# Attention scores of two heads: from one shared 96-row contraction to one 64-row half of the array for each head

## The edit

Each head of the pair now has its 48 rows on a half of the partitions: head 0 from partition 0, head 1 from partition 64, for queries and keys alike, and two rows for the shift lie behind each. So the key rows need no zeros and half as much memory, and a matmul contracts over 48 or 50 rows instead of 96 or 100. The two blocks of the maxima go into one tile of two banks and are issued one behind the other at the head of the unit; one reduction over 128 x 2 x 512 takes both heads' maxima, and one wait per unit guards both banks. `scoresT` moves up from behind the miscellaneous products to directly behind the maxima's blocks.

```diff
 ROWS = len(Q_PART) * HD
-ROWS_ALL = 2 * ROWS
-ROWS_M = ROWS_ALL + 4
+ROW_TILE = 64
+ROWS_M = ROWS + 2
...
-        scores = [ctx.enter_context(nc.psum_tensor(f"scores{n}", [P, S], F32)) for n in range(2)]
+        scores = ctx.enter_context(nc.psum_tensor("scores", [P, 2, S], F32))
...
-        k_rows = [sb(f"k_rows{n}", [P, H, S], BF16) for n in range(2)]
+        k_rows = [sb(f"k_rows{n}", [P, PAIRS, S], BF16) for n in range(2)]
...
                 for hp in range(2):
-                    h = 2 * pair + hp
-                    last = nc.tensor.matmul(scoresT[s % 2][:, hp, :], k_rows[b.buf][0:ROWS_M, h, kt * P:(kt + 1) * P],
-                                            q_rows[b.buf][0:ROWS_M, pair, :], start=True, stop=True)
+                    r = ROW_TILE * hp
+                    last = nc.tensor.matmul(scoresT[s % 2][:, hp, :], k_rows[b.buf][r:r + ROWS_M, pair, kt * P:(kt + 1) * P],
+                                            q_rows[b.buf][r:r + ROWS_M, pair, :], start=True, stop=True)
                 last.then_inc(sm["scoresT_ready"], 1)
 
-            def max_unit(b, u, hp):
+            def max_unit(b, u):
...
-                    wait(pe, sm["max_done"], b, 2 * UNITS, 2 * u - 1 + hp)
-                nc.tensor.matmul(max_bank(b, u, hp), q_rows[b.buf][0:ROWS_ALL, pair, qt * P:(qt + 1) * P],
-                                 k_rows[b.buf][0:ROWS_ALL, 2 * pair + hp, :], start=True, stop=True
-                                 ).then_inc(sm["scores_ready"], 1)
+                    wait(pe, sm["max_done"], b, UNITS, u)
+                for hp in range(2):
+                    r = ROW_TILE * hp
+                    last = nc.tensor.matmul(max_banks(b, u)[:, hp, :], q_rows[b.buf][r:r + ROWS, pair, qt * P:(qt + 1) * P],
+                                            k_rows[b.buf][r:r + ROWS, pair, :], start=True, stop=True)
+                last.then_inc(sm["scores_ready"], 1)
...
                 for s in range(UNITS):
                     if units_of_max(i, s):
-                        max_unit(*units_of_max(i, s), 0)
+                        max_unit(*units_of_max(i, s))
+                    if has(i, "attend"):
+                        score_unit(i, s)
 
                     late = s % 16 == LAG
                     if step_of(i, s) and not late:
                         sum_step(*step_of(i, s))
-                    if units_of_max(i, s):
-                        max_unit(*units_of_max(i, s), 1)
...
-                    if has(i, "attend"):
-                        score_unit(i, s)
...
-                        for hp in range(2):
-                            wait(dve, sm["scores_ready"], b, 2 * UNITS, 2 * u + hp + 1)
-                            nc.vector.tensor_reduce(neg_max[:, 2 * (u // T) + hp, u % T:u % T + 1], max_bank(b, u, hp),
-                                                    AX_X, ALU.max, negate=True).then_inc(sm["max_done"], 1)
+                        wait(dve, sm["scores_ready"], b, UNITS, u + 1)
+                        nc.vector.tensor_reduce(neg_max[:, 2 * (u // T):2 * (u // T) + 2, u % T], max_banks(b, u)[:, :, :],
+                                                AX_X, ALU.max, negate=True).then_inc(sm["max_done"], 1)
```

More of the change, by code:

```diff
@@ L132, in build @@
         exponents = sb("exponents", [P, 3, T])
-        one_rows = sb("one_rows", [4, 2, S], BF16)
+        one_rows = sb("one_rows", [2, PAIRS, S], BF16)
         w_nat = sb("w_nat", [P, 3, D])
@@ L196, in build @@
         o_sb = sb("o_sb", [P, T, D])
-        names = """weights_in ff_in consts_set ident_set ident_made ones_made one_rows_set one_rows_made one_rows_in
-            k_zeroed values_zeroed w_transposed w_copied bv_done abs_done abs_summed thr_done neg_done
+        names = """weights_in ff_in consts_set ident_set ident_made ones_made one_rows_made one_rows_in
+            values_zeroed w_transposed w_copied bv_done abs_done abs_summed thr_done neg_done
             tern_done diff_done ternary_done ffT_done ffT_copied""".split()
@@ L251, in early, with max_banks @@
             return b.reg is None and b.offset == 0 and u < LEAD
-        def max_bank(b, u, hp):
-            return scoresT[1][:, hp, :] if early(b, u) and u % 2 else scores[hp][:, :]
+        def max_banks(b, u):
+            return scoresT[1] if early(b, u) and u % 2 else scores
         def step_of(turn, s):
@@ L278, in _ @@
             for n in range(2):
-                for pair in range(PAIRS):
-                    sp.dma_start(k_rows[n][ROWS_ALL:ROWS_M, 2 * pair:2 * pair + 2, :], one_rows[:, :, :]
-                                 ).then_inc(sm["one_rows_in"], DMA)
+                for hp in range(2):
+                    r = ROW_TILE * hp + ROWS
+                    sp.dma_start(k_rows[n][r:r + 2, :, :], one_rows[:, :, :]).then_inc(sm["one_rows_in"], DMA)
             def shift_out(b, g):
@@ L290, in shift_out @@
                 for hp in range(2):
-                    r = ROWS_ALL + 2 * hp
+                    r = ROW_TILE * hp + ROWS
                     sp.dma_start(q_rows[b.buf][r:r + 2, 4 * g:4 * g + 4, :],
@@ L334, in body @@
                     wait(sp, sm["scoresT_ready"], i, UNITS, UNITS, setup)
-                    if prep.reg is None and prep.offset < 2:
-                        sp.wait_ge(sm["k_zeroed"], prep.offset + 1)
                     for which, rows in ((0, q_rows), (1, k_rows)):
                         for hp in range(2):
[L339 to L342, removed]
+                            sp.dma_start(rows[prep.buf][ROW_TILE * hp:ROW_TILE * hp + ROWS, :, :],
                                          part_dram[which].rearrange("(r hp) k q -> hp k r q", hp=2)[hp]
@@ L385, in score_unit @@
                     pe.wait_ge(sm["ffT_copied"], 1)
-                    pe.wait_ge(sm["one_rows_in"], DMA * 2 * PAIRS)
-                    wait(pe, sm["max_done"], b, 2 * UNITS, 2 * LEAD)
+                    pe.wait_ge(sm["one_rows_in"], DMA * 4)
+                    wait(pe, sm["max_done"], b, UNITS, LEAD)
                 if s % 16 == 0:
@@ L391, in score_unit @@
                 for hp in range(2):
-                    h = 2 * pair + hp
-                    last = nc.tensor.matmul(scoresT[s % 2][:, hp, :], k_rows[b.buf][0:ROWS_M, h, kt * P:(kt + 1) * P],
-                                            q_rows[b.buf][0:ROWS_M, pair, :], start=True, stop=True)
+                    r = ROW_TILE * hp
+                    last = nc.tensor.matmul(scoresT[s % 2][:, hp, :], k_rows[b.buf][r:r + ROWS_M, pair, kt * P:(kt + 1) * P],
+                                            q_rows[b.buf][r:r + ROWS_M, pair, :], start=True, stop=True)
                 last.then_inc(sm["scoresT_ready"], 1)
-            def max_unit(b, u, hp):
+            def max_unit(b, u):
                 pair, qt = u // T, u % T
-                if u == 0 and hp == 0:
+                if u == 0:
                     wait(pe, sm["rows_loaded"], b, 4 * DMA, 4 * DMA)
                 if early(b, u):
-                    if u == 1 and hp == 0:
+                    if u == 1:
                         pe.wait_ge(sm["ffT_copied"], 1)
-                    wait(pe, sm["max_done"], b, 2 * UNITS, 2 * u - 3 + hp)
+                    wait(pe, sm["max_done"], b, UNITS, u - 1)
                 else:
-                    wait(pe, sm["max_done"], b, 2 * UNITS, 2 * u - 1 + hp)
-                nc.tensor.matmul(max_bank(b, u, hp), q_rows[b.buf][0:ROWS_ALL, pair, qt * P:(qt + 1) * P],
-                                 k_rows[b.buf][0:ROWS_ALL, 2 * pair + hp, :], start=True, stop=True
-                                 ).then_inc(sm["scores_ready"], 1)
+                    wait(pe, sm["max_done"], b, UNITS, u)
+                for hp in range(2):
+                    r = ROW_TILE * hp
+                    last = nc.tensor.matmul(max_banks(b, u)[:, hp, :], q_rows[b.buf][r:r + ROWS, pair, qt * P:(qt + 1) * P],
+                                            k_rows[b.buf][r:r + ROWS, pair, :], start=True, stop=True)
+                last.then_inc(sm["scores_ready"], 1)
             def sum_step(b, w, half):
@@ L679, in _ @@
         def _(dve):
-            def setup_rows():
-                for n in range(2):
-                    nc.vector.memset(k_rows[n][0:ROWS_ALL, :, :].bitcast(F32), 0.0).then_inc(sm["k_zeroed"], 1)
             def setup_ff():
@@ L746, in split_shift @@
             def split_shift(b, g):
-                wait(dve, sm["max_done"], b, 2 * UNITS, UNITS * (g + 1))
+                wait(dve, sm["max_done"], b, UNITS, UNITS // 2 * (g + 1))
                 wait(dve, sm["shift_ready"], b, 2, g - 1)
@@ L867, in body @@
                                                     ).then_inc(sm["xs_done"], 1)
-                            if prep.reg is None and prep.offset == 0:
-                                setup_rows()
                         if s == 29:
@@ L887, in _ @@
             nc.gpsimd.memset(ones[:, :], 1.0).then_inc(sm["ones_made"], 1)
```

(2 more changed lines are left out.)

## The program it belongs to

```python
xn = layernorm(x)
q, k, v = (xn @ W.T + b for W, b in ((Wq, bq), (Wk, bk), (Wv, bv)))   # 16 heads of 8
qk = einsum("bhqd,bhkd->bhqk", q, k) / sqrt(512)
p = softmax(qk, axis=-1) * triu(ones((512, 512)))                    # masked after the softmax
z = einsum("bhqk,bhkd->bhqd", p, v)
...                                    # residual, layer norms, feed-forward, residual
```

## Baseline

| | |
|---|---|
| device time, median of 3 | 1230.2 us |
| span of the profiled execution | 1223.3 us |
| TensorE (PE) busy | 1094.7 us, 89% |
| VectorE (DVE) busy | 904.8 us, 74% |
| ScalarE (ACT) busy | 846.9 us, 69% |
| GpSimd (POOL) busy | 699.0 us, 57% |
| chain that ended last | PE 81%, DVE 8%, issue 4%, ACT 4% |
| mean granted TensorE clock | 0.955 |

### One profiled run, no edit

How to read it: one execution, slowest core, us unless ns; L and a number is a source line. 1 busy time by engine, 2 the same in 40 slices (tenths; PEclk the granted TensorE clock), 3 DMA queues, 4 the chain that set the end, 5 groups by cost and what they waited for, 6 DMA issues and landing times.

```text
span 1223.3 us, 28679 instructions
## 1 busy us (share of the span) xinstructions
PE 1094.7 (89%) x8941; PEld 443.6 (36%) x8941; DVE 904.8 (74%) x2010; ACT 846.9 (69%) x1234; POOL 699.0 (57%) x1275
## 2 busy tenths in 40 slices
PE   2589999999999799979999699996999999999824
PEld 0223334344343334324343343433343443433222
DVE  5787987878888587857888488885878788785131
ACT  2127677877777677766778577775787877777832
POOL 5223364757567385745848275672857575645542
PEclk9869999999999899989999899998999999999966
DMA  3341414041232314040141402323140412200000
GB/s 111 69 105 46 103 39 97 24 107 40 77 75 63 82 35 106 24 124 25 44 106 29 106 20 79 73 63 72 46 105 20 110 32 73 60 28 3 27 9 9
DMA packets 100795, 75.38 MB, mean 62 GB/s; under 512 B 8544, under 2 KB 100448, under 8 KB 100640
## 3 DMA queue, kind: packets, MB, share of 16 engines
q1 hardware_dynamic: 100640, 73.43, 24.1%
HBM read 39.19 MB, written 34.08 MB: 60 GB/s over the span
## 4 chain that ended last, share of the span: by engine, by line
PE 81%; DVE 8%; issue 4%; ACT 4%; POOL 3%; DMA 0%; SPq 0%; ACTq 0%; POOLq 0%; DVEq 0%
PE scores L408 21%; PE scoresT L393 16%; PE sums L425 14%; PE sums L435 7%; PE sums L429 6%; PE misc L485 5%; PE misc L517 4%; DVE neg_max L800 4%; PE misc L475 2%; PE misc L493 1%; PE misc L441 1%; PE misc L527 1%; PE misc L500 1%; PE misc L531 1%; ACT hT L621 1%
## 5 line engine op out<-in xcount | busy, mean ns | idle before, releaser
L800 DVE TENSOR_REDUCE neg_max<-scores 128x1 f32<-128x512 f32 x1000 | 667.9, 686 | 205.2 <-PE scores L408 201.1
L672 ACT ACTIVATE probs<-scoresT 128x1024 f32<-128x1024 f32 x512 | 514.2, 1021 | 164.4 <-PE scoresT L393 163.1
L922 POOL TENSOR_SCALAR_AFFINE_SELECT diag<-probs 128x256 f32<-128x256 f32 x512 | 210.8, 413 | 351.8 <-ACT probs L672 336.9
L408 PE MATMUL scores<-k_rows,q_rows 96*128 96x512 bf16 x1000 | 386.7, 390 | 25.3 <-DVE neg_max L800 11.7
L393 PE MATMUL scoresT<-q_rows,k_rows 100*128 100x512 bf16 x1024 | 308.1, 382 | 2.1 <-ACT probs L672 2.1
L425 PE MATMUL sums<-probs,one_only 128*32 128x512 f32 (+3 forms) x2048 | 192.9, 449 | 26.5 <-issue 23.0
L408 PEld LDWEIGHTS scores<-k_rows,q_rows 96*128 96x128 bf16 x1000 | 96.3, 96 | 323.6 <-DVE neg_max L800 143.4
L393 PEld LDWEIGHTS scoresT<-q_rows,k_rows 100*128 100x128 bf16 x1024 | 96.2, 100 | 109.1 <-issue 56.1
L435 PE MATMUL sums<-probs,v_one 128*32 128x128 f32 (+2 forms) x1536 | 119.6, 383 | 0.0
L429 PE MATMUL sums<-diag,v_only 128*32 128x128 f32 x2048 | 107.6, 282 | 0.0
L425 PEld LDWEIGHTS sums<-probs,one_only 128*32 128x32 f32 x2048 | 41.0, 108 | 129.8 <-issue 90.2
(11 more groups left out here) (144 smaller groups left out, 1181.0 us busy)
## 6 DMA issues: line engine op xcount, KB each, us to landing
part_dram<-parts SPq DMA_DIRECT2D x192, 128.0 KB, 2.3
q_rows<-part_dram SPq DMA_DIRECT2D x32, 384.0 KB, 5.3
k_rows<-part_dram SPq DMA_DIRECT2D x32, 384.0 KB, 8.0
x_in<-in_L_attn_embedded_dram SPq DMA_DIRECT2D x16, 256.0 KB, 2.8
xn_dram<-xn SPq DMA_DIRECT2D x16, 256.0 KB, 2.2
x_res<-in_L_attn_embedded_dram SPq DMA_DIRECT2D x16, 256.0 KB, 7.8
xn_res<-xn_dram SPq DMA_DIRECT2D x16, 256.0 KB, 8.9
out_dram<-o_sb SPq DMA_DIRECT2D x16, 256.0 KB, 2.4
```

What stands on the lines that cost most here:

```text
L408: nc.tensor.matmul(max_bank(b, u, hp), q_rows[b.buf][0:ROWS_ALL, pair, qt * P:(qt + 1) * P], k_rows[b.buf][0:ROWS_ALL, 2 * pair + hp, :], ...
L672: nc.scalar.activation(probs[s % RING][:, :, :], scoresT[s % 2][:, :, :], ACT.Exp, scale=INV_SQRT_S).then_inc(sm["exp_done"], 1)
L800: nc.vector.tensor_reduce(neg_max[:, 2 * (u // T) + hp, u % T:u % T + 1], max_bank(b, u, hp), AX_X, ALU.max, negate=True).then_inc(sm["max ...
L922: nc.gpsimd.affine_select(out=diag[s % RING][:, :, :], in_=probs[s % RING][:, :, kt * P:(kt + 1) * P], compare_op=ALU.is_ge, fill=0.0, bas ...
```

## Timing with the edit

Run time went up by 3.9%.

The kernel got slower: 1275.9 us (median of 4 runs, 1274.04 to 1279.68) against 1228.5 us in the same session, a ratio of 1.039 with a 95% interval of 1.0347 to 1.0433. The prediction was 1085 us, between 1020 and 1175.

The account below looks back on a forecast made before the run. The prediction took TensorE to bound the kernel: about 0.5 us less a unit, 260 us over 512 units, half turned into waits, so some 150 us less. It forecast 1085 us, 1020 to 1175 holding it 8 times in 10.

Parts of the forecast that it names:

- keeps its two buffers and gets its scores earlier: ScalarE's exponential of 1.02 us: it was to keep two buffers and receive scoresT earlier, with no cost counted.
- the halves of the array work side by side: TensorE's pairs: scoresT from 0.43 to about 0.22 us, the maxima from 0.64 to about 0.33 us.
- The way to the other side that the prediction named: Array halves do not run together, TensorE waits for VectorE on the single set of banks: about 1240 us; no separate chance.
- the units that could still get shorter: Unit length: 2.25 to about 1.95 us, some 150 us less, half of TensorE's 260 us saving turned into waits.
- the loop of one pair of banks: Both banks held through the 1.2 us reduction, then the new pair's 0.4 to 0.6 us and two hand-overs: 1.7 to 1.9 us.
- One reduction over 1024 columns: VectorE's joint reduction of both heads' maxima: estimated at 1.2 us, giving VectorE back 0.17 us a unit.

## Afterwards

### Why the prediction was wrong

**The main cause: scoresT was moved up on TensorE, and ScalarE kept its order.** The change put the pair of scoresT ahead of the unit's sums and miscellaneous products, but ScalarE still handled its other work of the unit, above all the copy of the miscellaneous product and the gelu, before the exponential of those scores. Ahead of such a copy ScalarE stood idle with the scores ready (1.14 us in the unit at 602 us), and TensorE, in program order, waited on the late exponential of an earlier unit, with everything behind it. These waits of TensorE came to 46.3 us. Ten of them, 2.92 to 3.41 us each and 29.8 us together, stand behind the gelu; most of the others take 0.15 to 0.39 us each and lie at units in which ScalarE has a copy or a normalisation. Two of ScalarE's waits in the changed kernel (us in total, times, longest):

```profile
ACT shiftT L660 <- PE misc L445: 36.5, 22, 10.3
ACT xnT L644 <- PE misc L438: 29.1, 16, 3.3
```

These are copies of products that TensorE now makes after scoresT; in the kernel before, the two waits took 18.3 and 12.7 us. Two runs settle it from both ends. With scoresT put back at the end of the unit and nothing else undone, the kernel took 1201.5 us instead of 1275.9. With scoresT left at the head and ScalarE's exponential moved to the head of its unit as well, it took 1198.9 us, and TensorE's wait for the exponential ahead of scoresT fell from 46.3 to 1.9 us. Either takes 74 to 77 us off the changed kernel, more than the 47 us that the change lost, and either one is 2.2 to 2.4% faster than the kernel before. With a bank and a reduction for each head, as before the change, moving scoresT to the head cost even more (1217.0 to 1370.7 us), so the joined banks are not needed for the loss. The failed step of the prediction is its statement that the exponential "keeps its two buffers and gets its scores earlier": earlier scores were counted as no cost, and the sum has no term for what stands ahead of the exponential on ScalarE.

**Right: the halves of the array work side by side.** The pair of scoresT advances the chain by 0.22 us instead of 0.43, as forecast, and the maxima's pair by 0.32 to 0.34 us instead of twice 0.32. Behind a wait a pair takes more, 0.39 to 0.41 us. With the changed order on the whole array the kernel took 1360.0 us (one run), with the halves 1275.9. The Trainium skill, in "TensorE: Matmul & The Clock Gate", Part 3, on packing small matmuls, says that several matmuls on different tiles of the array run concurrently in it; the trace agrees (0.22 us a pair). The way to the other side that the prediction named, about 1240 us because the halves take turns, is thus wrong in its mechanism, though its time lies nearer the measured 1275.9 us than the forecast of 1085.

**Wrong size: the units that could still get shorter.** Even in the repaired order 28 to 30 us were gained, not 150. The forecast took 0.5 us a unit, 260 us in all, off TensorE and let 150 of them reach the end. With scoresT back at the end TensorE's busy time fell by 136 us (1094.7 to 958.7), and its idle time rose by 112 us (128.6 to 240.7), so about a fifth reached the end. The forecast went from 2.25 to 1.95 us a unit. The starts of the gelu, one a sequence, measure a unit; first the kernel before, then the changed one, then the one with scoresT at the end:

```profile
541.49 1.91 ACT L621 ACTIVATE hT<-up_sb 128x2048 f32<-128x2048 f32 x1
618.43 1.91 ACT L621 ACTIVATE hT<-up_sb 128x2048 f32<-128x2048 f32 x1
684.54 1.91 ACT L621 ACTIVATE hT<-up_sb 128x2048 f32<-128x2048 f32 x1
```

```profile
561.34 1.91 ACT L616 ACTIVATE hT<-up_sb 128x2048 f32<-128x2048 f32 x1
639.76 1.91 ACT L616 ACTIVATE hT<-up_sb 128x2048 f32<-128x2048 f32 x1
711.36 1.91 ACT L616 ACTIVATE hT<-up_sb 128x2048 f32<-128x2048 f32 x1
```

```profile
535.97 1.91 ACT L616 ACTIVATE hT<-up_sb 128x2048 f32<-128x2048 f32 x1
611.73 1.91 ACT L616 ACTIVATE hT<-up_sb 128x2048 f32<-128x2048 f32 x1
675.61 1.91 ACT L616 ACTIVATE hT<-up_sb 128x2048 f32<-128x2048 f32 x1
```

The program's loop makes two sequences a turn, so every second sequence holds the edge of the loop, where TensorE stands idle for some 8 us (2.83 and 5.72 in the kernel before, from 540 to 550 us). Before, a sequence with the edge in it took 76.9 us and one without 66.1, so a plain unit took 66.1 / 32 = 2.07 us and not 2.25. The forecast took the 72 us from 552 to 624 as about 32 units, which gives 2.25; the trace of the kernel before holds 68 matmuls of scoresT there, which is 34 units of 2.12 us. With scoresT at the end a plain sequence took 63.9 us, 2.00 us a unit, close to the 1.95 forecast; the changed kernel took 71.6. So the target was about right and the start too high: a plain unit got 0.07 us shorter, not 0.30.

**Half right: the loop of one pair of banks.** The prediction put it at 1.7 to 1.9 us, and the chain shows 1.72. It is not the cause of the loss: with the banks apart again, scoresT still at the head, the kernel was slower still (1370.7 us), and the maxima's blocks then ran one after the other (348.5 us busy instead of 202.6). With scoresT at the end, too, the joined banks did better than banks apart (1201.5 against 1217.0 us). But the reduction holds much of the gain back: with scoresT at the end, and half the columns left out of the reduction, the kernel took 1138.7 instead of 1201.5 us. How much of that is the loop, and how much VectorE's lighter load (855.0 to 589.6 us busy), is not shown. The maxima of the changed kernel start at 601.06, 603.46, 605.17, 607.90 and 609.62 us: units with a miscellaneous product take 2.40 and 2.73 us and the others 1.71 and 1.72. So TensorE, with its waits for ScalarE (0.27 and 0.39 us), sets the pace in one unit and the loop in the next, and neither makes up for the other. The Trainium skill, in "TensorEngine Tiling (Array Packing)", under PSUM Bottleneck, says that tiling speeds up TensorE but not the emptying of PSUM, which may become the limit after a fourfold speed-up; the run with half the columns agrees (62.8 us less), here after a twofold one.

**A small part, and a consequence: the clock.** The mean granted clock fell from 0.955 to 0.936. The fall goes with the waits: after the 2.93 us at the gelu the granted clock was 0.59 from 645 to 649 us, and the 16 matmuls of the next miscellaneous product took 3.44 us; with scoresT at the end, where TensorE did not wait there, the same 16 took 2.05 us. Over the whole kernel that group was busy for 82.9 us against 69.2. The mean clock by itself decides little: with the exponential first, two runs at 0.932 took 1199.0 and 1199.3 us, one at 0.957 took 1198.3.

What stays open: how the same order of the unit with one pair of banks would do on the whole array with scoresT at the end, and how the kernel would run with the full reduction and a second pair of banks. Neither was tried.

### What to carry to other kernels

When an instruction is moved within one engine's program, read the program of the engine that consumes its result: if that engine still has long work ahead of it, or something that the first engine now makes later, the move is a delay, not a head start, and it comes back as a wait for the buffer. Before a saving per unit is worked out, take the length of a unit from a stretch without edges and look at which wait ends last in each kind of unit, since a saving counts only in the units that the faster engine paces. Joining two buffers to let two matmuls run side by side makes one loop of producer and consumer, whose length (here 1.72 us) is then a floor for every unit; here it paid even so.

### What was not expected of the hardware

One reduction over 1024 columns took 1.220 us against twice 0.686 us, which the prediction had guessed well at 1.2. Not expected was that TensorE's granted clock also fell in the middle of a sequence; in the kernel before it was 1.00 from 610 to 680 us, where TensorE was busy for 69.86 of 70 us. It fell after TensorE's wait at the gelu, and once more some 20 us later. Stretches of the kernel after, the columns being length, busy us of TensorE, its weight loads, VectorE, ScalarE and GpSimd, then granted clock, DMA share and GB/s:

```profile
645.00:649.00 4.00, 4.00 (x28) 3.36 (x20) 0.00 (x0) 1.55 (x4) 3.42 (x5) 0.59 1.15 178
...
659.50:663.00 3.50, 3.35 (x39) 1.52 (x32) 3.47 (x6) 2.57 (x4) 2.23 (x3) 1.00 0.56 155
663.00:667.00 4.00, 3.15 (x41) 1.19 (x37) 3.64 (x12) 1.25 (x3) 2.73 (x6) 0.80 0.02 4
```

The first fall has an idle stretch ahead of it: from 640 to 644 us TensorE was busy for 1.14 us, still at 1.00. Ahead of the second it was busy for 3.35 of 3.5 us at 2.4 GHz, and then part of the next 4 us, in which it was busy for 3.15, was granted only 1.2 GHz (mean 0.80). What decided the second is not shown: from 676.5 to 684 us it was busy for 6.06 of 7.5 us and kept 1.00. In the slowest kernel, with the banks apart and scoresT at the head, the mean of the whole run was 0.894.
